# A selective scan: who makes the roots and shifts of the normalisations, and who adds the residual

### What is the reference?

```python
def _layernorm(x, axis=-1, eps=1e-05):
    m = jnp.mean(x, axis=axis, keepdims=True)
    v = jnp.var(x, axis=axis, keepdims=True)
    return (x - m) / jnp.sqrt(v + eps)

proj = hidden_states @ in_proj_w                     # 512 -> 2 x 1024
x, z = jnp.split(proj, 2, axis=-1)
xc = silu(conv_b + causal depthwise conv of x over time, K = 4)
ssm_p = jnp.einsum('bdl,ed->ble', xc, x_proj_w)      # R + 2 N = 64 rows
dt_r, Bm, Cm = rmsnorm of its three parts
dt = softplus(dt_r @ dt_proj_w + dt_bias)
h = exp(dt * A) * h + dt * B * x                     # over 256 steps, 1024 x 16 states
ys = sum over the 16 states of h * C
y = (ys + D_param * xc) * silu(z)
out = jnp.einsum('bdl,hd->blh', y, out_proj_w)
x = x + _layernorm(out)
```

### What was edited?

The power on GpSimd becomes Ln, a copy with the sign turned, Exp and copies with a scale on ScalarE, which also makes the shift. The output tile is scaled from PSUM into `x_in`, which frees its bank at once, and GpSimd adds it to the residual rows. On ScalarE the dt task now comes last among those of its slot. Some tasks move by a slot. Declarations of tiles and semaphores are left out of the diff.

```diff
@@ -809,9 +809,9 @@
         13: [("dt", 5), ("x", 2), ("y", 2)], 14: [("conv_first", 2)], 15: [("conv", 2)],
         16: [("x_first", 3)], 17: [("dt", 6), ("x", 3), ("y", 3)], 18: [("conv_first", 3)],
         19: [("conv", 3)], 20: [("out_part", 4)],
-        21: [("ssm_first", 0), ("ssm", 0), ("dt", 7), ("y", 4)], 22: [("ssm_mean", 0), ("out_part", 5)],
-        23: [("out_part", 6)], 24: [("ssm_apply", 0), ("z_first", 0)],
-        25: [("z", 0), ("out", 1), ("y", 5)], 26: [("dt", 8), ("z_first", 1)], 27: [("z", 1)],
+        21: [("dt", 7), ("ssm_first", 0), ("ssm", 0), ("y", 4)], 22: [("out_part", 5)],
+        23: [("ssm_mean", 0), ("out_part", 6)], 24: [("out", 1)],
+        25: [("ssm_apply", 0), ("z_first", 0), ("z", 0), ("y", 5)], 26: [("dt", 8), ("z_first", 1)], 27: [("z", 1)],
         28: [("z_first", 2)], 29: [("dt", 9), ("z", 2), ("y", 6), ("out_scale", 1)],
         30: [("z_first", 3), ("z", 3), ("out_apply", 1)], 31: [("out_store", 0)],
     }
@@ -819,14 +819,18 @@
 
 
     AHEAD = {"pool": 3, "act": 2, "dve": 0, "pe": 0, "sp": 0}
-    BEHIND = {"act": {"turn": 1, "x": 1, "z": 1, "conv": 1, "ssm": 1, "ssm_mean": 1, "dt": 1},
-              "dve": {"out": 2}, "pool": {"out": 3, "dt": 1}, "pe": {}, "sp": {}}
+    BEHIND = {"act": {"turn": 1, "x": 1, "z": 1, "conv": 1, "ssm": 2, "ssm_mean": 1, "dt": 1},
+              "dve": {"out": 2}, "pool": {"dt": 1, "out_apply": 1}, "pe": {}, "sp": {}}
     assert DC == 8 and TC == 2 and N % G == 0
     TASKS = {engine: [[] for _ in range(SLOTS)] for engine in AHEAD}
     for engine, behind in BEHIND.items():
         for slot, planned in PLAN.items():
             for name, n in planned:
                 TASKS[engine][slot + behind.get(name, 0)].append((name, n))
+
+
+    for tasks in TASKS["act"]:
+        tasks.sort(key=lambda task: task[0] == "dt")
 
     front = [task for slot in range(SLOTS) for task in PLAN.get(slot, [])
              if task[0] in ("turn", "x", "conv", "z", "ssm", "ssm_mean")]
@@ -901,9 +904,8 @@
     decay_ready, input_ready = sem("decay_ready"), sem("input_ready")
     scanned, weighed, summed = sem("scanned"), sem("weighed"), sem("summed")
     y_skip, y_ready = sem("y_skip"), sem("y_ready")
-    out_done, out_read, y_used = sem("out_done"), sem("out_read"), sem("y_used")
-    var_out, rstd_out = sem("var_out"), sem("rstd_out")
-    shift_x, shift_out, out_normed = sem("shift_x"), sem("shift_out"), sem("out_normed")
+    out_done, y_used = sem("out_done"), sem("y_used")
+    stats_out, scales_out, out_normed = sem("stats_out"), sem("scales_out"), sem("out_normed")
     x_ready = sem("x_ready")
     dve_order = sem("dve_order")
     pace = sem("pace")
@@ -1072,7 +1074,7 @@
     def gpsimd(pool):
         X = nc.gpsimd
         X.memset(ident[:], 0.0).then_inc(consts_ready, 1)
-        X.memset(minus_half[:], -0.5).then_inc(consts_ready, 1)
+        X.memset(ln_eps[:], LN_EPS).then_inc(consts_ready, 1)
         X.memset(padded[:, :, :, 0:K - 1], 0.0).then_inc(consts_ready, 1)
         X.memset(rms_eps[:], RMS_EPS).then_inc(consts_ready, 1)
         X.memset(group_mean[:], 0.0).then_inc(consts_ready, 1)
@@ -1104,11 +1106,6 @@
             X.tensor_tensor(state[:, g, :].rearrange("p (n l) -> p n l", n=GN), a,
                             B_all[:, parity, g * GN:(g + 1) * GN, :], ALU.mult).then_inc(input_ready, 1)
 
-        def norm(t, n):
-            b, _ = t
-            pool.wait_ge(var_x, b + 1)
-            X.tensor_tensor(rstd[:], var_eps[:], minus_half[:, 0:TC], ALU.pow).then_inc(rstd_x, 1)
-
         def spread_taps(t, n):
 
             b, _ = t
@@ -1144,13 +1141,16 @@
             X.tensor_tensor(z[:, parity, j, :], xc[:, parity, j, :], z[:, parity, j, :], ALU.mult)\
                 .then_inc(y_ready, 1)
 
-        def out(t, n):
-            b, _ = t
-            pool.wait_ge(var_out, b * TC + n + 1)
-            X.tensor_tensor(out_rstd[:], out_var_eps[:], minus_half[:, 0:1], ALU.pow).then_inc(rstd_out, 1)
+        def out_apply(t, k):
+            b, _ = t
+            pool.wait_ge(out_normed, b * TC + k + 1)
+            if k == 0:
+                pool.wait_ge(res_loaded, b * 16 + 16)
+            pool.sem_inc(pace, 1)
+            X.tensor_tensor(x_res[:, k, :], x_in[:, k, :], x_res[:, k, :], ALU.add).then_inc(x_ready, 1)
 
         return Batches("pool", pool, main, {
-            "norm": norm, "norm_apply": spread_taps, "dt": make_dt, "y": gate_y, "out": out})
+            "out_apply": out_apply, "norm_apply": spread_taps, "dt": make_dt, "y": gate_y})
 
     def scalar(act):
         A = nc.scalar
@@ -1178,10 +1178,25 @@
                                     scale=A_neg[:, j, g * GN + n:g * GN + n + 1])
             last.then_inc(decay_ready, 1)
 
+        def scales(scales_ready, done, scale, bias, mean_var):
+
+            A.activation(scale, mean_var[:, :, 1], ACT.Ln, bias=ln_eps[:, 0:1])
+            A.activation(bias, mean_var[:, :, 0], ACT.Copy, scale=-1.0).then_inc(scales_ready, 1)
+            act.wait_ge(scales_ready, done + 1)
+            A.activation(scale, scale, ACT.Exp, scale=-0.5).then_inc(scales_ready, 1)
+            act.wait_ge(scales_ready, done + 2)
+            for k in range(scale.shape[1]):
+                last = A.activation(bias[:, k:k + 1], bias[:, k:k + 1], ACT.Copy, scale=scale[:, k:k + 1])
+            last.then_inc(scales_ready, 1)
+            act.wait_ge(scales_ready, done + 3)
+
         def norm_apply(t, n):
 
             b, _ = t
-            act.wait_ge(shift_x, b + 1)
+            if isinstance(b, int) and b == 0:
+                act.wait_ge(consts_ready, 10)
+            act.wait_ge(stats_x, b + 1)
+            scales(scales_x, b * 3, rstd[:], shift[:], mean_var)
             for k in range(TC):
                 last = A.activation(x_in[:, k, :], x_in[:, k, :], ACT.Identity,
                                     bias=shift[:, k:k + 1], scale=rstd[:, k:k + 1])
@@ -1189,9 +1204,9 @@
 
         def out_scale(t, k):
             b, _ = t
-            normed = out_bank(b, k)[:, 0:H]
-            act.wait_ge(shift_out, b * TC + k + 1)
-            A.activation(normed, normed, ACT.Identity, bias=out_shift[:], scale=out_rstd[:])\
+            act.wait_ge(stats_out, b * TC + k + 1)
+            scales(scales_out, (b * TC + k) * 3, out_rstd, out_shift, out_mean_var.rearrange("p (o s) -> p o s", o=1))
+            A.activation(x_in[:, k, :], out_bank(b, k)[:, 0:H], ACT.Identity, bias=out_shift[:], scale=out_rstd[:])\
                 .then_inc(out_normed, 1)
 
         def bank_full(b, task):
@@ -1303,15 +1318,7 @@
             for k in range(TC):
                 after(V.bn_stats(stat6[:], x_in[:, k, :]))
                 after(V.bn_aggr(mean_var[:, k, :], stat6[:]))
-            after(V.tensor_scalar(var_eps[:], mean_var[:, :, 1], LN_EPS, None, ALU.add))
-            dve.sem_inc(var_x, 1)
-
-        def norm_apply(t, n):
-            b, _ = t
-            dve.wait_ge(rstd_x, b + 1)
-            dve.sem_inc(pace, 1)
-            after(V.scalar_tensor_tensor(shift[:], mean_var[:, :, 0], -1.0, rstd[:], ALU.mult, ALU.mult))
-            dve.sem_inc(shift_x, 1)
+            dve.sem_inc(stats_x, 1)
 
         def ssm_apply(t, n):
             b, parity = t
@@ -1337,33 +1344,14 @@
             dve.wait_ge(out_done, b * TC + k + 1)
             dve.sem_inc(pace, 1)
             after(V.bn_stats(stat6[:], out_bank(b, k)[:, 0:H]))
+            wait(dve, out_normed, b * TC + k)
+            dve.sem_inc(pace, 1)
             after(V.bn_aggr(out_mean_var[:], stat6[:]))
-            after(V.tensor_scalar(out_var_eps[:], out_mean_var[:, 1:2], LN_EPS, None, ALU.add))
-            dve.sem_inc(var_out, 1)
-
-        def out_scale(t, k):
-            b, _ = t
-            dve.wait_ge(rstd_out, b * TC + k + 1)
-            dve.sem_inc(pace, 1)
-            after(V.scalar_tensor_tensor(out_shift[:], out_mean_var[:, 0:1], -1.0, out_rstd[:],
-                                         ALU.mult, ALU.mult))
-            dve.sem_inc(shift_out, 1)
-
-        def out_apply(t, k):
-            b, _ = t
-            dve.wait_ge(out_normed, b * TC + k + 1)
-            dve.sem_inc(pace, 1)
-            normed = out_bank(b, k)[:, 0:H]
-            if k == 0:
-                dve.wait_ge(res_loaded, b * 16 + 16)
-            after(V.tensor_tensor(x_res[:, k, :], normed, x_res[:, k, :], ALU.add))
-            dve.sem_inc(out_read, 1)
-            dve.sem_inc(x_ready, 1)
+            dve.sem_inc(stats_out, 1)
 
         return Batches("dve", dve, main, {
-            "norm": norm, "norm_apply": norm_apply,
-            "ssm_apply": ssm_apply,
-            "y": skip_y, "out": out, "out_scale": out_scale, "out_apply": out_apply, "end": restart})
+            "norm": norm, "ssm_apply": ssm_apply,
+            "y": skip_y, "out": out, "end": restart})
 
     def tensor(pe):
         T_ = nc.tensor
@@ -1470,7 +1458,7 @@
             if part == 0 and bank is front_bank:
                 pe.wait_ge(front_read, BATCHES * NF)
```

(9 more changed lines are left out.)

### Where does the old version spend its time?

How to read it: one execution, slowest core, us unless ns; L and a number is a source line. 1 busy time by engine, 2 the same in 40 slices (tenths; PEclk the granted TensorE clock), 3 DMA queues, 4 the chain that set the end, 5 groups by cost and what they waited for, 6 DMA issues and landing times. The chain is left out here.

```text
span 1821.8 us, 21447 instructions
## 1 busy us (share of the span) xinstructions
PE 1663.4 (91%) x6226; PEld 1108.7 (61%) x6226; DVE 1496.9 (82%) x2229; ACT 967.6 (53%) x1986; POOL 890.6 (49%) x692
## 2 busy tenths in 40 slices
PE   8999999999999789999999999999899999674896
PEld 3445454444446468677777687687687677442742
DVE  4778888778874499999998998998998999994545
ACT  3234333333333378677776686785776776551300
POOL 1111211211130377777777777777677777781111
PEclk9999999999999899999999999999999999997989
DMA  8001001000010300301202102103003003003101
GB/s 314 24 12 35 18 19 35 18 18 17 24 34 7 139 29 1 117 1 49 80 1 94 36 1 94 35 1 129 1 1 128 1 1 116 1 1 108 57 29 64
DMA packets 40004, 85.96 MB, mean 47 GB/s; under 512 B 8336, under 2 KB 9616, under 8 KB 39888
## 3 DMA queue, kind: packets, MB, share of 16 engines
q1 hardware_dynamic: 39888, 84.60, 13.3%
HBM read 71.75 MB, written 12.85 MB: 46 GB/s over the span
## 5 line engine op out<-in xcount | busy, mean ns | idle before, releaser
L1104 POOL TENSOR_TENSOR c_state<-c_dtx,c_B_all 128x1024 f32<-128x1024 f32 x256 | 601.7, 2355 | 129.6 <-PE c_y L1381 127.4
L1294 DVE TENSOR_TENSOR_SCAN c_decay<-c_decay,c_state 128x1024 f32<-128x1024 f32 x256 | 586.3, 2290 | 26.0 <-DVE c_x_res L1359 6.0
L1381 PE MATMUL c_y<-c_state,c_ident 128*128 128x256 f32 x2048 | 497.8, 387 | 55.9 <-DVE c_state L1296 54.5
L1177 ACT ACTIVATE c_decay<-c_dt,c_A_neg 128x256 f32<-128x256 f32 x1024 | 426.7, 464 | 215.3 <-DVE c_state L1296 206.9
L1381 PEld LDWEIGHTS c_y<-c_state,c_ident 128*128 128x128 f32 x2048 | 390.0, 193 | 148.1 <-DVE c_state L1296 63.5
L1296 DVE TENSOR_TENSOR c_state<-c_decay,c_C_all 128x1024 f32<-128x1024 f32 x256 | 313.4, 1224 | 8.8
L1413 PE MATMUL c_front<-c_xnT,c_in_proj 128*128 128x256 f32 x992 | 240.8, 388 | 3.8 <-ACT c_z L1236 2.9
L1413 PEld LDWEIGHTS c_front<-c_xnT,c_in_proj 128*128 128x128 f32 x992 | 185.3, 191 | 47.4 <-issue 15.8
L690 PE MATMUL a_down_bank<-a_w_down,a_actT 128*128 128x512 f32 x352 | 161.6, 608 | 4.5 <-ACT a_actT L601 4.5
L648 PE MATMUL a_mm<-a_w_gate,a_xnT 128*128 128x512 f32 (+1 forms) x384 | 153.4, 556 | 2.4 <-ACT a_xnT L548 1.4
L648 PE MATMUL a_mm<-a_w_up,a_xnT 128*128 128x512 f32 (+1 forms) x384 | 155.1, 554 | 0.0
(11 more groups left out here) (250 smaller groups left out, 1845.6 us busy)
## 6 DMA issues: line engine op xcount, KB each, us to landing
c_B_all<-bc_rows SPq DMA_DIRECT2D x32, 512.0 KB, 7.6
c_C_all<-bc_rows SPq DMA_DIRECT2D x32, 512.0 KB, 8.7
a_x_in<-x SPq DMA_DIRECT2D x16, 256.0 KB, 2.7
c_in_proj<-in_proj SPq DMA_DIRECT2D x2, 2048.0 KB, 16.3
a_x_res<-x SPq DMA_DIRECT2D x16, 256.0 KB, 2.6
x_after_router<-a_x_out SPq DMA_DIRECT2D x16, 256.0 KB, 2.1
c_x_in<-x_after_router SPq DMA_DIRECT2D x8, 512.0 KB, 3.9
c_x_res<-x_after_router SPq DMA_DIRECT2D x8, 512.0 KB, 3.7
```

The lines of the kernel that those rows point to most:

```text
L1104: X.tensor_tensor(state[:, g, :].rearrange("p (n l) -> p n l", n=GN), a, B_all[:, parity, g * GN:(g + 1) * GN, :], ALU.mult).then_inc(inpu ...
L1177: last = A.activation(decay[g % 2][:, n, :], dt[:, j % 2, :], ACT.Exp, scale=A_neg[:, j, g * GN + n:g * GN + n + 1])
L1294: V.tensor_tensor_scan(hidden, hidden, state[:, g, :], 0.0, ALU.mult, ALU.add).then_inc(scanned, 1)
L1381: last = T_.matmul(y_bank[j % 2][:, 0:L], ident[:], state[:, g, n * L:(n + 1) * L], start=(g == 0 and n == 0), stop=(g == G - 1 and n == G ...
```

### How long did it take before?

| | |
|---|---|
| profiled execution, its own time | 1823.58 us |
| its span | 1821.8 us |
| busy over the span | TensorE (PE) 91%, VectorE (DVE) 82%, ScalarE (ACT) 53%, GpSimd (POOL) 49% |
| 1160 to 1280 us, within the scan stage | PE 116.13, DVE 112.25, ACT 84.15, POOL 89.51 us of 120 |
| granted TensorE clock there | 1.00 |
| scan of one slot (line 1294), 256 times | 2290 ns each |
| its weighing with C (line 1296), 256 times | 1224 ns each |
| GpSimd's product (line 1104), 256 times | 2355 ns each |
| silu of z (line 1242), once a batch, first and last start | 639.6 and 1537.5 us |
| load of `x_in`, issue to landing, median of 8 | 3.9 us |

### What was predicted before the run?

VectorE was taken to set the scan stage's pace, TensorE next. Five batches with a new wait gain about 1 us each, the other three 5 to 7 us each, together about 22 us: 1799 us, range 1775 to 1822 us.

### Faster or slower?

The edit cost 1.1% of the run time.

The changed kernel takes 1841.53 us (median of 4 runs, 1839.03 to 1848.61) against 1820.71 us of the kernel before: a ratio of 1.011, 95% interval 1.0089 to 1.0131. It is slower, by about 21 us. The profiled execution took 1840.66 us, its span is 1838.9 us.

A forecast was written before the change was run, and what follows sets the result against it.

The forecast's parts named there:

- what bounds the stage: Scan stage: VectorE sets the pace, busy 112 of 120 us; TensorE, busy 116 of 120, is the next limit.
- a new wait: End of five batches: VectorE stands about 6 to 7 us for x_in, loaded only after the residual rows' store.
- The way from the product's start to the landing of `x_in`: GpSimd's slot 31 product starts 1143.68, x_res ready near 1147.5, load out near 1148.5, landing 1152.4 us.
- VectorE's relief: Per batch, residual adds 2.3, small-shift wait 0.6, eps 1.0, shift 0.7, most of RMS root's 3.3: about 7.9 us.
- the wait for the RMS root: VectorE: the root moves relative to TensorE's ssm product, which should remove most of a 3.3 us wait per batch.
- TensorE's limit: The three batches without the new wait gain 5 to 7 us each, where TensorE becomes the limit.
- eps and the shift: Work leaving VectorE per batch: eps on the variance 1.0 us, the shift 0.7 us.
- The way to slower that it named: Late x_in also stops TensorE: five ends cost 13 us, not 7; 30 us more, 1829 us; slower by over 0.3%: 0.16.

### Why was the prediction wrong?

**Main cause.** GpSimd's second residual add of a batch stands behind GpSimd's product of slot 31. The DMA queue loads the next `x_in` only after the store that waits for this add (and the add reads `x_in` itself, so the load could not simply go ahead of it). So VectorE, which sets the pace, stood 53.6 us in five batches. With nothing changed but GpSimd's two adds of a batch placed two slots earlier, that wait is 5.3 us and the kernel takes 1794.0 us in place of 1841.5 us. Those 47.5 us are more than the whole loss of 20.8 us against the kernel before, and far more than the 2.9 us by which the kernel before itself differed between the two sessions.

**Right: what bounds the stage, and that a new wait appears.** The prediction said that VectorE sets the pace with TensorE close behind, and that the late load would make VectorE wait in exactly five batches. Both hold: the wait occurs in five batches and nowhere else. The 6 to 7 us that it forecast for that wait fit a kernel in which the add alone goes to GpSimd and nothing else changes: there it lasted 7.4 us a batch, and the kernel took 1836.8 us.

**Wrong: the length of the wait in the changed kernel.** The prediction took 6 to 7 us; it was 10.7 us. It held GpSimd's product in its old place (start 1143.68 us, 2.6 us ahead of VectorE's normalisation) and moved only VectorE, by 1 us, so that the product would start 1.6 us before VectorE was ready. In the changed kernel it starts at 1148.23 us, 2.1 us *after* VectorE was ready (1156.62 - 10.46 = 1146.16 us). The way from the product's start to the landing of `x_in` was right: 8.4 us there, 8.7 forecast. Measured in the same way, in all five batches alike, the product starts 1.6 us before VectorE is ready with the add alone on GpSimd, 0.3 us before it with the whole change and ScalarE's old order of dt, and 2.1 us after it with the whole change. Of these 3.7 us beyond the forecast, 2.3 come with the new order: dt stands behind a copy of z that itself waits 2.33 us for TensorE, and GpSimd's dt and product stand behind ScalarE's dt. With that order undone the wait was 8.9 us and the kernel took 1824.0 us. The other 1.4 us come with the roots, the shifts and the moved tasks together; which of them isn't shown.

**Wrong: what VectorE's relief is worth.** The prediction took 7.9 us a batch off VectorE and set the whole of it against the wait in the five batches. Of these 7.9 us, 3.1 are work and 4.8 are waits. The kernel with the adds two slots earlier has the same relief and next to no wait for `x_in`, and it takes 125.8 us a batch against 129.3 us before: 3.4 us. That is about the work alone: VectorE is busy 29.8 us less in the whole changed kernel than before, 3.7 us a batch. The waits did not go but moved. From 800 to 1500 us VectorE is idle for 45 us both before and in the kernel with the earlier adds; the wait for the RMS root fell from 3.3 to 1.4 us a time, and that for ScalarE's decays rose from 3.0 to 17.8 us in all. TensorE is busy there 98% of the time, which makes it the likely reason; no run tests that. For the batches without a wait the prediction had put TensorE's limit in, 5 to 7 us each; they gave 4.4, 4.1 and 7.2 us. The work itself was partly an accident of timing: eps and the shift, put at 1.0 and 0.7 us a batch, took 0.2 us each in the kernel with the add alone moved, where GpSimd's products no longer ran beside them. So the five batches stand at 3.4 us gained and 10.0 us lost (135.8 against 125.8), not at 7.9 gained and 7 lost, and that turns 22 us faster into 17 us slower: 5 x 6.6 - 15.7 = 17.3 us, the difference of the two spans being 17.1 us.

**Missed: TensorE's clock after the wait.** TensorE stands about 8 us while VectorE waits and comes back at a granted clock of 0.50, which is 1.2 of 2.4 GHz; a group of eight matmuls takes 3.78 us there in place of 1.89, and VectorE waits 8.8 us, in four places between 800 and 1500 us, for the output projection. With 16 matmuls of constants, whose results nobody reads, filling TensorE's idle time in four of the five waits, the clock stayed at 1.00, that wait of VectorE fell to 1.1 us and the kernel went from 1841.5 to 1833.3 us: 2.1 us of the 10.0 us a batch. The Trainium skill, in "TensorE: Matmul & The Clock Gate", Part 1, says that an idle array falls back to 1.2 GHz and that sustained work gives it 2.4 GHz again; this trace agrees (0.50, then 0.82, then 1.00 in stretches of 4 us after the wait).

**The way to slower that it named** was that the late `x_in` also holds TensorE, 13 us an end, 1829 us. TensorE did stand, 8 us each time, and its time is nearest to what came, but most of the loss was VectorE's own longer wait.

**What the rest of the change is worth.** With the add back on VectorE the kernel takes 1805.1 us, 18.5 us less than the kernel before in the same session: roots and shifts on ScalarE with the moved tasks are a gain. The Trainium skill, in "GPSIMD Engine Reference", section 4.1, puts GpSimd at about twice VectorE's time for operations with two inputs; here the add took 1267 ns, against 679 ns on VectorE with one operand in PSUM (1.87 times) and 694 ns with both in SBUF (1.83 times). That slower engine was no loss where its time is not waited for: with the adds on it but earlier the kernel is 11 us faster than with them on VectorE.

**Left open.** Undoing ScalarE's order gave 17.6 us while the waits for `x_in` shrank by 9.3 us over five batches. VectorE's waits for the decays shrank by another 7.4 us and that for the RMS root grew by 3.3 us, which leaves about 4 us unaccounted for, and why dt last costs at the decays isn't shown. The adds two slots earlier together with ScalarE's old order were not tried. A separate tile for the scaled output, with the load ahead of the store, was not tried.

### What carries over to other kernels?

When work moves to an engine off the critical path, follow its last piece through everything that stands behind it in order, a store and the load after it on the same queue too, and ask when the limiting engine reaches that load. Place the piece relative to the limiting engine as it will run *after* the change, not in its old place. And count as relief of the limiting engine its work, not its waits, where another engine is nearly as busy: here 3.7 us less work a batch gave 3.4 us, and the waits that were to go came back at another place.

### What did the runs show of the hardware?

- In an idle time of TensorE of 8.1 us the granted clock fell to 0.50, and it stayed there from the stretch at 1158 us to that at 1166 us, into the renewed work; with 1.80 us of idle time at the same place it stayed at 1.00.
- A VectorE instruction on 128 x 2 elements can take as long as a product of GpSimd. In the kernel before, one that adds eps to the variance:

```profile
1276.80 2.35 POOL L1104 TENSOR_TENSOR c_state<-c_dtx,c_B_all 128x1024 f32<-128x1024 f32 x1 [2.12 <-PE c_y L1381]
1276.83 2.34 DVE L1306 TENSOR_SCALAR c_var_eps<-c_mean_var 128x2 f32<-128x2 f32 x1
```

  From 620 to 1620 us there are 14 such instructions, for eps and for the shift. The eight that began while a product ran on GpSimd took 0.89 to 2.35 us, and each ended within 0.02 us after that product; the six others took 0.15 to 0.17 us. The scans of 128 x 1024, beside the same products, kept their 2.29 us, and the instructions on 128 x 1 elements their 0.15 us. What holds the first kind back isn't shown.
- The four small activations of a root and shift of one output tile on ScalarE (Ln at 1138.42 us to the start of the scaling at 1139.39 us) take 0.97 us in all.
